# A selective-scan layer: convolution ahead of the gate's in_proj, both silus at position 32, the delta chain spread over positions 34 to 53, and the second norm's last step on ScalarE

## What was changed

The preparation is placed anew. The convolution's fills follow in_proj's first half (positions 17 to 25), the gate's half of in_proj comes behind them (27 to 31), and both silus stand at position 32 (before: 41). The chain behind them, x_proj, dt_proj and softplus, is spread over 34 to 53 (before: 43 to 56), and softplus's exponential and logarithm are steps of their own. The norms of the section after next are placed earlier. The last step of the second norm, (hm - mean) * rstd, goes from VectorE at position 6 to ScalarE at positions 58 and 60 of the section before, as hm * rstd + (-mean * rstd), with two more small operations on GpSimd. The table of exp and ln is loaded right behind silu_g in all sections, not in the first two alone.

```diff
 PRE_POS = dict(
-    ln1=-29, ln1b=-28, ln1_rs=-26, ln2a=-23, ln2b=-23, ln2s=-22, ln2sb=-22, ln2_rs=-19, hn=6, hnb=6, hxm=7, hx=9, move=8,
+    ln1=-44, ln1b=-42, ln1_rs=-40, ln2a=-38, ln2b=-35, ln2s=-32, ln2sb=-30, ln2_rs=-28, hn=-6, hnb=-4, hxm=7, hx=9, move=8,
     hnT0=10, hnT0_out=11, hnT1=11, hnT1_out=12,
-    in0=12, in0b=13, in0_out=14, in1=14, in1b=15, in1_out=16, in2=16, in2b=17, in2_out=18, in3=18, in3b=19, in3_out=20,
-    res0=20, res0b=21, res0_out=22, res1=22, res1b=23, res1_out=24, res2=24, res2b=25, res2_out=26, res3=26, res3b=27,
-    res3_out=28,
-    conv0=28, conv0b=29, conv0c=30, conv0_out=31, conv1=31, conv1b=32, conv1c=33, conv1_out=34,
-    conv2=34, conv2b=35, conv2c=36, conv2_out=37, conv3=37, conv3b=38, conv3c=39, conv3_out=40,
-    silu_x=41, silu_g=41, dr=43, drb=44, dr_out=45, bc=45, bcb=46, bc_out=47, dt0=47, dt0_out=48, ct=48, ct_out=49,
-    dt1=49, dt1_out=50, dt2=50, dt2_out=51, dt3=51, dt3_out=52,
-    softplus0=51, softplus1=53, delta0=53, du0=54, delta1=55, du1=56,
-    yd0=52, yd0_out=53, yd1=53, yd1_out=54, yd2=54, yd2_out=55,
+    in0=13, in0b=13, in0_out=14, in1=14, in1b=14, in1_out=15, in2=15, in2b=15, in2_out=16, in3=16, in3b=16, in3_out=17,
+    conv0=17, conv0b=17, conv0c=18, conv0_out=19, conv1=19, conv1b=19, conv1c=20, conv1_out=21,
+    conv2=21, conv2b=21, conv2c=22, conv2_out=23, conv3=23, conv3b=23, conv3c=24, conv3_out=25,
+    res0=27, res0b=27, res0_out=28, res1=28, res1b=28, res1_out=29, res2=29, res2b=29, res2_out=30, res3=30, res3b=30,
+    res3_out=31, silu_x=32, silu_g=32,
+    dr=34, drb=34, dr_out=35, bc=35, bcb=35, bc_out=36, dt0=36, dt0_out=37, ct=37, ct_out=38, dt1=38, dt1_out=39,
+    dt2=44, dt2_out=45, dt3=46, dt3_out=47, softplus0=43, softplus0l=44, softplus1=48, softplus1l=50,
+    delta0=45, du0=47, delta1=51, du1=53, yd0=50, yd0_out=51, yd1=52, yd1_out=53, yd2=54, yd2_out=55,
 )
...
-        AHEAD = 42
+        AHEAD = 33
...
                 if step == "ln2_rs":
-                    rsqrt(mv_p, rs_p, s_pst, s_prs, 2 * k + 1)
+
+                    gp.wait_ge(s_pst, 2 * k + 2)
+                    gp.wait_ge(s_prs, 2 * k + 2)
+                    wait(gp, s_nrm, 4 * k)
+                    gp.tensor_tensor(rs_p[:, 0, :], mv_p[:, :, 1], eps_c[:, :], ALU.add).then_inc(s_nrm, 1)
+                    gp.tensor_tensor(rs_p[:, 2, :], zero_c[:, :], mv_p[:, :, 0], ALU.subtract).then_inc(s_nrm, 1)
+                    gp.wait_ge(s_nrm, 4 * k + 1)
+                    gp.tensor_tensor(rs_p[:, 1, :], rs_p[:, 0, :], mhalf[:, :], ALU.pow).then_inc(s_nrm, 1)
+                    gp.wait_ge(s_nrm, 4 * k + 3)
+                    gp.tensor_tensor(rs_p[:, 3, :], rs_p[:, 2, :], rs_p[:, 1, :], ALU.mult).then_inc(s_nrm, 1)
...
+                if step in ("hn", "hnb"):
+                    if step == "hn":
+                        act.wait_ge(s_nrm, 4 * k + 4)
+                        if k > 0:
+                            act.wait_ge(s_pp, filled(k - 1, "dt3"))
+                            act.wait_ge(s_brow, 32 * k)
+                    for j in (0, 1) if step == "hn" else (2, 3):
+                        last = nc.scalar.activation(hn[:, j, :], hm[:, j, :], ACT.Identity, scale=rs_p[:, 1, j:j + 1],
+                                                    bias=rs_p[:, 3, j:j + 1])
+                    last.then_inc(s_hn, 1)
...
                     nc.scalar.activation(sres[:, k % 2, :, :], sres[:, k % 2, :, :], ACT.Silu).then_inc(s_sres, 1)
-                    if 0 < k < 3:
+                    if k > 0:
                         exp_and_ln()
...
                     nc.scalar.activation(lp, lp, ACT.Exp, scale=-1.0).then_inc(s_lp, 1)
+                if step in ("softplus0l", "softplus1l"):
+                    u = int(step[8])
+                    lp = du[:, k % 2, 2 * u:2 * u + 2, :]
                     act.wait_ge(s_lp, 4 * k + 2 * u + 1)
                     nc.scalar.activation(lp, lp, ACT.Ln, bias=1.0).then_inc(s_lp, 1)
...
-                if step in ("hn", "hnb"):
-                    dve.wait_ge(s_prs, 4 * k + 4)
-                    if k > 0 and step == "hn":
-                        dve.wait_ge(s_pp, filled(k - 1, "dt3"))
-                        dve.wait_ge(s_brow, 32 * k)
-                    for j in (0, 1) if step == "hn" else (2, 3):
-                        last = nc.vector.scalar_tensor_tensor(hn[:, j, :], hm[:, j, :], mv_p[:, j, 0:1],
-                                                              rs_p[:, 1, j:j + 1].to_broadcast((P, D)),
-                                                              ALU.subtract, ALU.mult)
-                    last.then_inc(s_hn, 1)
```

More of the change, by code:

```diff
@@ L54 @@
     dr=26, drb=26, dr_out=27, dt0=28, dt1=28, bc=29, bcb=29, dt2=30, dt3=30, ct=31,
-    dt0_out=29, dt0_relu=29, dt1_out=29, dt1_relu=29, softplus0=29, bc_out=30, dt2_out=31, dt2_relu=31, dt3_out=31,
-    dt3_relu=31, softplus1=33, delta0=33, du0=34, delta1=34, du1=35, ct_out=34,
+    dt0_out=29, dt0_relu=29, dt1_out=29, dt1_relu=29, softplus0=29, softplus0l=29, bc_out=30, dt2_out=31, dt2_relu=31, dt3_out=31,
+    dt3_relu=31, softplus1=33, softplus1l=33, delta0=33, du0=34, delta1=34, du1=35, ct_out=34,
     yd0=64, yd0_out=64 + 1, yd1=64 + 1, yd1_out=64 + 2, yd2=64 + 2, yd2_out=64 + 3,
     res0=64 + 3, res0b=64 + 3, res0_out=64 + 4, res1=64 + 4, res1b=64 + 4, res1_out=64 + 5, res2=64 + 5, res2b=64 + 5,
-    res2_out=64 + 6, res3=64 + 6, res3b=64 + 6, res3_out=64 + 7, silu_g=64 + 41,
+    res2_out=64 + 6, res3=64 + 6, res3b=64 + 6, res3_out=64 + 7, silu_g=64 + 32,
 )
-FIRST_POS = dict(PRE_POS, ln1=0, ln1b=1, ln1_rs=3, ln2a=4, ln2b=5, ln2s=6, ln2sb=7, ln2_rs=8, hn=9, hnb=10, hxm=11,
+FIRST_POS = dict(PRE_POS, ln1=0, ln1b=1, ln1_rs=3, ln2a=4, ln2b=5, ln2s=6, ln2sb=7, ln2_rs=8, hn=9, hnb=10, hxm=11, hnT0=12, hnT0_out=13, hnT1=13, hnT1_out=14,
                  hx=13)
@@ L73 @@
              1: dict(oproj=40, oproja=41, oprojb=42, oprojc=43, x1=45, x1_rs=46, xh=48, xhT=49, xhT_out=50)}
-PRE_FILLS = ("hnT0", "hnT1", "in0", "in1", "in2", "in3", "res0", "res1", "res2", "res3", "conv0", "conv1", "conv2",
-             "conv3", "dr", "bc", "dt0", "ct", "dt1", "dt2", "dt3", "yd0", "yd1", "yd2")
+PRE_FILLS = ("hnT0", "hnT1", "in0", "in1", "in2", "in3", "conv0", "conv1", "conv2", "conv3", "res0", "res1", "res2",
+             "res3", "dr", "bc", "dt0", "ct", "dt1", "dt2", "dt3", "yd0", "yd1", "yd2")
 HEAD_FILLS = ("hnT0", "hnT1", "in2", "in3", "in0", "in1", "conv0", "conv1", "dr", "dt0", "dt1", "bc", "dt2", "dt3", "ct",
@@ L190, in build @@
         mv_p = sb("mv_p", [P, JT, 2])
-        rs_p = sb("rs_p", [P, 2, JT])
+        rs_p = sb("rs_p", [P, 4, JT])
         yg_c = sb("yg_c", [P, KI, CH])
@@ L202, in build @@
         rs_a = sb("rs_a", [P, 4, JC])
-        zero_c = sb("zero_c", [P, JC])
+        zero_c = sb("zero_c", [P, JT])
         nav = sb("nav", [P, 1])
@@ L229, in build @@
                                                         sem("s_prs"), sem("s_hm"), sem("s_hn"))
+        s_nrm = sem("s_nrm")
         s_hxm, s_hx, s_hxd, s_move, s_pp, s_ppf = (sem("s_hxm"), sem("s_hx"), sem("s_hxd"), sem("s_move"), sem("s_pp"),
@@ L499, in _ @@
         def _(gp):
[L500 to L504, removed]
             gp.memset(ident[:, :], 0.0).then_inc(s_id0, 1)
@@ L544, in pre @@
                 if step == "ln1_rs":
-                    rsqrt(mv_p, rs_p, s_pst, s_prs, 2 * k)
-                if step == "ln2_rs":
-                    rsqrt(mv_p, rs_p, s_pst, s_prs, 2 * k + 1)
+                    wait(gp, s_hn, 2 * k)
+                    gp.wait_ge(s_pst, 2 * k + 1)
+                    gp.tensor_tensor(rs_p[:, 0, :], mv_p[:, :, 1], eps_c[:, :], ALU.add).then_inc(s_prs, 1)
+                    gp.wait_ge(s_prs, 2 * k + 1)
+                    gp.tensor_tensor(rs_p[:, 1, :], rs_p[:, 0, :], mhalf[:, :], ALU.pow).then_inc(s_prs, 1)
+                if step == "ln2_rs":
+                    gp.wait_ge(s_pst, 2 * k + 2)
[7 more added lines that the diff above has]
+                    gp.tensor_tensor(rs_p[:, 3, :], rs_p[:, 2, :], rs_p[:, 1, :], ALU.mult).then_inc(s_nrm, 1)
                 if step == "hxm":
@@ L583, in post @@
                     gp.tensor_tensor(rs_a[:, 0, :], mv_a[:, :, 1], eps_c[:, 0:JC], ALU.add).then_inc(s_ars, 1)
-                    gp.tensor_tensor(rs_a[:, 2, :], zero_c[:, :], mv_a[:, :, 0], ALU.subtract).then_inc(s_ars, 1)
+                    gp.tensor_tensor(rs_a[:, 2, :], zero_c[:, 0:JC], mv_a[:, :, 0], ALU.subtract).then_inc(s_ars, 1)
                     gp.wait_ge(s_ars, 4 * a + 1)
@@ L939, in pre @@
                         dve.wait_ge(s_x1st, 16) if k == 1 else dve.wait_ge(s_x, 16 * max(k, 1))
+                        wait(dve, s_nrm, 4 * k)
                     stats(x_of(k), st_p, mv_p, s_pch, 3 * k + 1, s_pst, step == "ln1b")
                 if step == "ln2a":
-                    dve.wait_ge(s_prs, 4 * k + 2)
+                    dve.wait_ge(s_prs, 2 * k + 2)
                     if k % 2 == 0 and k > 0:
```

## The computation

```
h   = layernorm(x) * (1 + ca) + sa                 # first norm
h2  = layernorm(h) * norm_w + norm_b               # second norm
xs, res = split(h2 @ in_proj_w)                    # 512 + 512
xs  = silu(causal_depthwise_conv(xs, 4 taps))
dr, B, C = split(xs @ x_proj_w)                    # 128 + 16 + 16
delta = softplus(dr @ dt_proj_w + dt_proj_b)
s[t] = exp(delta[t] * A) * s[t-1] + delta[t] * B[t] * xs[t]
y[t] = sum_n C[t] * s[t] + D * xs[t]
x  = x + ga * ((y * silu(res)) @ out_proj_w + h)
h  = layernorm(x) * (1 + cb) + sb                  # the expert is chosen by h's last token
x  = x + gb * (h + 0.3 * ((gelu(h @ W1[e] + b1[e]) @ W2[e] + b2[e]) @ Wo + bo))
```

## Baseline

| | |
|---|---|
| median of 3 executions | 1259.91 us (1259.59 to 1260.28) |
| profiled execution: its own time, span | 1265.35 us, 1263.6 us |
| VectorE (DVE) busy | 1053.5 us, 83% |
| TensorE (PE) busy | 945.1 us, 75% |
| GpSimd (POOL) busy | 938.7 us, 74% |
| ScalarE (ACT) busy | 687.4 us, 54% |
| mean granted TensorE clock | 0.869 |
| chain that ended last | PE 33%, DVE 24%, POOL 16%, issue 15%, ACT 7% |

### Its profile

One profiled execution on the slowest core, in us unless ns is written; L12 is line 12 of the kernel. 1 busy time (PEld: TensorE's weight loads), 2 busy tenths in 40 slices (PEclk: granted clock), 3 DMA queues, 4 the chain that ended last, 5 costly groups with the idle time before them and its releaser, 6 DMA issues.

```text
span 1263.6 us, 13946 instructions
## 1 busy us (share of the span) xinstructions
PE 945.1 (75%) x4280; PEld 638.9 (51%) x4280; DVE 1053.5 (83%) x1342; ACT 687.4 (54%) x1112; POOL 938.7 (74%) x562
## 2 busy tenths in 40 slices
PE   4847774887568786897678695898679695766788
PEld 1424443543444455654555464654565464555667
DVE  3689998999979987999888987999899877998820
ACT  1535673456435665467555574556656484546352
POOL 5069979987977588896977679787988669788300
PEclk9978996898679796998789896898889896979799
DMA  5112121311131321410141321220122231421010
GB/s 141 45 38 88 58 61 42 109 42 44 42 125 43 100 73 59 133 51 26 48 148 48 100 65 63 101 84 26 51 100 68 79 85 48 152 72 38 9 42 34
DMA packets 64827, 87.79 MB, mean 69 GB/s; under 512 B 15722, under 2 KB 52590, under 8 KB 63726
## 3 DMA queue, kind: packets, MB, share of 16 engines
q1 hardware_dynamic: 43138, 44.94, 10.9%
q10 hardware_dynamic: 21616, 41.97, 10.4%
HBM read 70.80 MB, written 16.09 MB: 69 GB/s over the span
## 4 chain that ended last, share of the span: by engine, by line
PE 33%; DVE 24%; POOL 16%; issue 15%; ACT 7%; DMA 3%; ACTq 1%; DVEq 0%; POOLq 0%; SPq 0%
DVE h L902 8%; POOL h L531 8%; DVE y L912 7%; PE pH L1115 6%; PE pq L1283 4%; PE pq L1270 4%; PE pp L1201 3%; PE pp L1188 3%; DVE hm L947 3%; POOL delta L560 3%; PE pp L1219 2%; POOL z L540 2%; PE pY L1123 2%; ACT pA L652 2%; PE pA L1270 1%
## 5 line engine op out<-in xcount | busy, mean ns | idle before, releaser
L531 POOL TENSOR_TENSOR h<-du,b_bc 128x1024 f32<-128x1024 f32 x256 | 609.6, 2391 | 129.7 <-PE pH L1115 92.2
L652 ACT ACTIVATE pA<-delta,A_c 128x512 f32<-128x512 f32 x484 | 331.3, 691 | 274.4 <-DVE h L902 267.8
L1115 PE MATMUL pH<-ident,h 128*128 128x128 f32 x1536 | 263.3, 303 | 125.6 <-DVE y L912 87.9
L902 DVE TENSOR_TENSOR_SCAN h<-pA,h 128x512 f32<-128x512 f32 x240 | 288.3, 1213 | 53.3 <-ACT pA L652 47.2
L902 DVE TENSOR_TENSOR_SCAN h<-pA,carry,h 128x512 f32<-128x512 f32 x244 | 307.2, 1272 | 24.5 <-ACT pA L652 24.4
L912 DVE SCALAR_TENSOR_TENSOR y<-pH,C_t,y 128x512 f32<-128x512 f32 x384 | 280.5, 731 | 34.7 <-PE pH L1115 33.8
L1115 PEld LDWEIGHTS pH<-ident,h 128*128 128x128 f32 x1536 | 201.3, 156 | 209.6 <-DVE y L912 127.7
L540 POOL TENSOR_TENSOR z<-h,c_bc 128x512 f32<-128x512 f32 x128 | 166.5, 1301 | 12.6 <-DVE h L902 12.6
L1188 PE MATMUL pp<-hnT,w_in 128*128 128x512 f32 x248 | 127.8, 614 | 6.7 <-ACT y L777 3.3
L1123 PE MATMUL pY<-ident,z 128*128 128x128 f32 x512 | 88.0, 300 | 40.5 <-POOL z L540 40.4
L1201 PE MATMUL pp<-xpre,diag_w 128*128 128x512 f32 x224 | 113.9, 623 | 0.0
(11 more groups left out here) (206 smaller groups left out, 1264.1 us busy)
## 6 DMA issues: line engine op xcount, KB each, us to landing
b_bc<-brow_d ACTq DMA_DIRECT2D x64, 512.0 KB, 3.7
c_bc<-crow_d ACTq DMA_DIRECT2D x64, 128.0 KB, 4.0
yg_d<-yg_s SPq DMA_DIRECT2D x7, 1024.0 KB, 3.9
yg_c<-yg_d SPq DMA_DIRECT2D x12, 512.0 KB, 5.5
w<-in_L_ffn_W SPq DMA_DIRECT2D x8, 512.0 KB, 3.5
x_t<-in_L_attn_x SPq DMA_DIRECT2D x7, 512.0 KB, 5.2
hx_d<-x_t SPq DMA_DIRECT2D x7, 512.0 KB, 4.4
hx_c<-hx_d SPq DMA_DIRECT2D x12, 256.0 KB, 5.6
```

The lines of the kernel that those rows point to most:

```text
L531: gp.tensor_tensor(h[:, i % HB, two, :], du[:, S % 2, two, :], b_bc[:, i // 2 % 2, i % 2:i % 2 + 1, :].to_broadcast((P, 2, TL)), ALU.mult) ...
L652: nc.scalar.activation(exp_place(i, dt), delta[:, S % 2, dt, :], ACT.Exp, scale=A_c[:, dt, n:n + 1]).then_inc(s_dA, 1)
L902: nc.vector.tensor_tensor_scan(h[:, i % HB, dt, :], exp_place(i, dt), h[:, i % HB, dt, :], first, ALU.mult, ALU.add).then_inc(s_scan, 1)
L1115: last = nc.tensor.transpose(pH[(NV * j + lt) % 2][:, dt * P:(dt + 1) * P], h[:, j % HB, dt, lt * P:(lt + 1) * P], ident[:, :])
```

## Measured

New time over old: 1.0231, so slower.

The changed kernel took 1289.9 us (1287.36 to 1291.44) against 1259.75 us before in the same session: 1.0231 times the time before, 95% interval 1.0216 to 1.0247. That is 30 us slower, where 23 us faster was forecast, and outside the forecast range. The profiled execution took 1289.57 us with a span of 1287.8 us.

The account below looks back on a forecast made before the run. VectorE was taken to bound the loop's sections, with waits for ScalarE's exponentials and TensorE's transposes. Gains of 46 us against costs of 23.5 us gave about -23 us, so 1237 us, range 1213 to 1262.

Parts of the forecast that it names:

- TensorE's room in the packed stretch: Positions 13 to 31: some 40 us of TensorE work in 42 us, ScalarE waiting for fills; 2 us x 7 = 14 us charged.
- its way to a slower kernel: Packed stretch: TensorE binds, fills come a position late, ScalarE starves scans by 8 us a preparation: 1279 us; slower, chance 0.18.
- The chain: Positions 45 to 53: spread GpSimd operations find gaps, 18 us back; about half the softplus crowd's waiting goes, 15 us back.
- GpSimd's crowd with w_out's scaling: Section end: gapless GpSimd operations delay an exponential, VectorE waits 4.63 us; spreading returns 3.7 us in each of four sections.
- VectorE's own work: Second norm's last step leaves VectorE: 4 x 0.48 = 1.9 us a preparation, 13 us won.
- The Gelu's table load: Gelu at position 41 loses the silus' shelter and buys another 1.28 us table load: 1.5 us x 5 = 8 us lost.
- the opening: Opening chain gains small operations: 1.5 us lost.

## Review

### Why the prediction was wrong

**The main cause.** The kernel became 30 us slower because TensorE got more work into a stretch than fits there, and VectorE some of its own into the same stretch. A section of 512 tokens has 64 positions, four to a slot. The change squeezes in_proj, convolution and the gate's in_proj from positions 12 to 40 into 13 to 31, and TensorE can't do them there as fast as VectorE passes those positions. With this packing alone put into the kernel before, the kernel took 1292.31 us against 1259.85 us; in slots 4 to 6 (positions 16 to 27) of seven sections TensorE was then busy for 191.2 of 192.5 us. With half of the convolution's matmuls left out of the changed kernel, nothing else moved, it took 1263.9 us in place of 1289.9 us, and VectorE's idle time in these slots fell from 31.5 to 13.2 us, against 13.0 us before the change. The second cause stands in the same slots: the change also moved norm work of VectorE into them, and with its second half put back beside the silus, packing and all else kept, the kernel took 1264.28 us.

**The step that failed: TensorE's room in the packed stretch.** The prediction set some 40 us of TensorE work against 42 us, 19 positions at the section's mean pace of 2.2 us, and charged 2 us a preparation. The work was sized rightly: with the packing alone TensorE was busy for 41.0 us in these 19 positions, on average over the seven sections. The room was not. The mean pace is that of a section with all its waits and extra work in it, and in the kernel before these 19 positions lasted 38.7 us on average, 31.5 to 48.0 us. Slots 4 to 6 of one section, 12 positions, lasted 22.30 us, 1.9 us a position, with TensorE busy 21.35 us of them at granted clock 1.00. With the packing alone the 19 positions lasted 43.8 us. The time charged was 14 us; the packing costs 32 us. The prediction had named this as its way to a slower kernel, at 8 us a preparation and 1279 us. It cost less, 32 us over seven preparations or 4.6 us each; that the kernel still came out above 1279 us is due to the next step, which had no term, and to gains that were smaller than counted.

**The step that was missing: what the moved norm work had covered.** The prediction priced only the four early exponentials as shelter for the silus. In the kernel before, VectorE also had the second half of the norms to do just then, 8 us of work that needs nothing from ScalarE. The change moved it to positions 26 to 34, partly into the slots where TensorE was now short. Put back beside the silus, it made the kernel 26 us faster: 1264.28 us. In the packed slots VectorE then held up TensorE: in one section four of these instructions took 4.29 us, two of them while GpSimd's products ran, where four of the same form took 1.66 us with GpSimd idle, and TensorE waited 2.70 us for the scan behind them. They were held up just so in the kernel before (1127 ns each on average, 1068 ns after the change), but there beside the silus, where VectorE had to wait anyway. The Trainium skill, page "SBUF — State Buffer", section "Who interferes with whom", says that a VectorE instruction with two inputs in SBUF contends with a GpSimd instruction that reads SBUF; the trace agrees, one of the four instructions having taken 2.57 us and ended 0.28 us after GpSimd's product. How the 26 us divide between TensorE no longer held up and the idle time filled at the silus was not measured.

**The chain: seen rightly where it was, not shown to be a gain.** The prediction counted 33 us back from spreading the delta and softplus steps. Slots 11 to 14 did become 36.6 us shorter. But the same kernel with the chain put back to positions 43 to 56 took 1288.68 us, no more than with it spread: what slots 11 to 14 gain, slots 7 to 10 lose, where the head of the chain now makes ScalarE wait for x_proj's two fills, 19.4 and 23.8 us over the run, against 3.0 and 19.1 us with the chain late. This was measured with the norm work away from the silus; with it beside them the chain was not tried alone. The part that was put down to GpSimd's crowd with w_out's scaling (3.7 us in each of four sections) didn't come at all. In those four sections the last slot's idle time is what it was (3.3 us in the first, 5.5 us in the others), and the wait of 4.63 us that the prediction had read stands there in the changed kernel too: GpSimd still works without a gap behind w_out's scaling, and ScalarE waits 6.59 us for one of its products. So that wait did not hang on the operations that were moved away.

**VectorE's own work: an engine's busy time taken for path time.** 13 us were counted for the norm step taken off VectorE. With it back there the kernel took 1288.58 us: nothing. In slots 0 to 3 VectorE waits for TensorE and ScalarE. Without the step its busy time there is 6.4 us less, its idle time 5.9 us more.

**The Gelu's table load: right in kind, somewhat small.** The prediction charged 8 us for the Gelu at position 41 that no longer shares the silus' shelter. With an operation that needs no table in place of that Gelu the kernel took 1278.14 us, 12 us less. This is what its tables cost in all; against the kernel before, the idle time of slot 10, where it stands, rose from 4.7 to 14.8 us over seven sections. The two loads of 1.28 us and the Gelu of 1.06 us stand between exponentials, and one scan came 2.44 us late. The Trainium skill, page "ScalarE: Activation LUTs", section "What ACT_TABLE_LOAD costs", gives about 1283 ns for the load itself, as the trace does, and a drain of about 1380 ns with it; here the load began 0.02 us after the exponential before it had ended and the Gelu 0.01 us after the load, so no drain is seen in the trace, and the measured 1.28 us are what counts here.

**How the parts add up.** Single parts tried in the changed kernel don't add: 26 us for the norms, 26 us for half of the convolution and 12 us for the Gelu are more than the 30 us lost, since each was measured in the company of the others. Taken one after another the runs do add up. The packing alone costs 32 us (1259.85 to 1292.31 us). All the rest of the change, with the norms' second half left beside the silus, gives 28 us back (to 1264.28 us). Moving that half away costs 26 us (to 1289.9 us). So behind the packing the early silus, the spread chain and what goes with them were worth 28 us together, where the prediction counted 46 us of gains less 8 us for the Gelu and 1.5 us for the opening. How these 28 us divide, and what they would be without the packing, stays open: silus at 32 need the fills before 32.

### What to carry to other kernels

Before work is packed more tightly on an engine, read that engine's busy time in the very stretch that takes it up, against the pace of that stretch and not the section's mean: 96% busy at full clock means that every added microsecond is paid. Ask of each step that moves what it had covered where it was, and whom it holds up where it goes: in this kernel, VectorE's norm work lengthened the slots of the silus by 1.4 us and cost 26 us where TensorE was short. And a wait beside a chain of steps can be the chain's own price, which moves with it: only a run with the chain moved tells whether it is won.

### What the runs showed of the hardware

An instruction of VectorE that is held up counts as busy in the profile. A scan of 128x512 took 1.19 to 1.28 us in all 484 records with its first input in PSUM, GpSimd running or not. With its first input in SBUF (the early exponentials in `hn` and `hnT`) the same scan took from 1.19 to 3.45 us, the 3.10 us one in the timeline of VectorE below ending 1.08 us after the product of GpSimd that it overlapped:

```profile
882.05 3.10 DVE L922 TENSOR_TENSOR_SCAN h<-hnT,carry,h 128x512 f32<-128x512 f32 x1
```

```profile
881.72 2.35 POOL L525 TENSOR_TENSOR h<-du,b_bc 128x1024 f32<-128x1024 f32 x1
```

A copy of 12 elements a partition was held still longer. It took 0.15 us in the shortest of four records and 1.37 us in the three others of the kernel before. In the changed kernel one took 6.98 us, while GpSimd ran four operations without a gap, and ended 0.03 us after the last of them:

```profile
361.81 6.98 DVE L1019 COPY xpre<-xpre 128x12 f32<-128x12 f32 x1
```

Such time is missing from the idle columns: in the changed kernel VectorE was busy only 1.8 us less with 15.5 us of work taken away, and the four copies of this kind alone grew from 4.3 to 10.3 us.
